# Decay limit moved behind the logarithm, and key distances multiplied by squared rates ahead of the loop

### What is the reference?

```python
p_ = softmax(where(mask, scores, -1e+32)) * mask
distcum = cumsum(p_, axis=-1)
disttotal = p_.sum(-1, keepdims=True)
pos = abs(idx[:, None] - idx[None, :])
dist = sqrt(clip((disttotal - distcum) * pos, 0.0))
gamma = -softplus(gammas)[None]                      # one rate per head
total_effect = clip(exp(dist * gamma), 1e-05, 100000.0)
scores = where(mask, scores * total_effect, -1e+32)
p = softmax(scores)
out = p @ v
```

### What does the change do?

The clip on POOL moves from before the logarithm to behind it. There the quantity is the logarithm of the normalised value, and if the distances were multiplied by the squared rate, the upper limit is one number for all rows, 2 ln(-ln 1e-5), and the lower one -100. So the clip takes two immediates and runs once per pair instead of once per unit, and waits for the logarithm. `most` and its multiplication on DVE go. Four tables `far` (one per pair of heads, 128 x 1024) hold distance times squared rate; POOL makes them before the loop, and its multiplication in the loop reads them in place of `pos`. The second exponential takes the scale -1.0 in place of a rate per row; the logarithm takes its bias as a number in place of a tile. The logarithm moves from 6 to 5 steps behind, the clip from 3 to 6, the root from 7 to 8.

```diff
-MAX, EXP, SCAN, FAR, CLIP = 1, 1, 2, 2, 3
-LOG, ROOT, EFFECT = 6, 7, 10
+MAX, EXP, SCAN, FAR, CLIP = 1, 1, 2, 2, 6
+LOG, ROOT, EFFECT = 5, 8, 10
-LN_FLOOR = math.log(1e-5)
+LN_LIMIT = 2 * math.log(-math.log(1e-5))
+LN_BELOW = -100.0
 # setup
-                dve.tensor_scalar(par[:, 0], e[:, 3], -1.0, None, ALU.mult).then_inc(sp, 1)
-                dve.reciprocal(e[:, 0], e[:, 3]).then_inc(sp, 1)
-                dve.wait_ge(sp, 3)
-                dve.scalar_tensor_tensor(par[:, 1], e[:, 0], LN_FLOOR ** 2, e[:, 0], ALU.mult, ALU.mult).then_inc(sp, 1)
+                dve.tensor_tensor(par[:], e[:, 3], e[:, 3], ALU.mult).then_inc(sp, 1)
 # attention, ACT
-                    act.wait_ge(sem("log"), m.n * NU + u + 2)
+                    act.wait_ge(sem("clipped"), m.n * (NU // 2) + u // 2 + 1)
                     act.activation(two(m, u), two(m, u), ACT.Exp, scale=0.5).then_inc(sem("root"), 1)
...
-                    act.activation(two(m, u), two(m, u), ACT.Exp, scale=rate(m)).then_inc(sem("effect"), 1)
+                    act.activation(two(m, u), two(m, u), ACT.Exp, scale=-1.0).then_inc(sem("effect"), 1)
...
+                    act.wait_ge(sem("rtot"), m.n * (NU // 2) + u // 2 + 1)
                     for v in (u, u + 1):
-                        act.wait_ge(sem("clipped"), m.n * NU + v + 1)
-                        act.activation(whole(m, v), whole(m, v), ACT.Ln, scale=rtot[:, m.p, COLUMN[v]:COLUMN[v] + 1], bias=tiny[:, 0:1]).then_inc(sem("log"), 1)
+                        act.wait_ge(sem("far"), m.n * NU + v + 1)
+                        act.activation(whole(m, v), whole(m, v), ACT.Ln, scale=rtot[:, m.p, COLUMN[v]:COLUMN[v] + 1], bias=TINY).then_inc(sem("log"), 1)
 # attention, DVE
-                        dve.reciprocal(rtot[:, m.p, u - 1:u + 1], totals(m, u - 1))
-                        dve.tensor_scalar(most[:, m.p, u - 1:u + 1], totals(m, u - 1), limit(m), None, ALU.mult).then_inc(sem("rtot"), 1)
+                        dve.reciprocal(rtot[:, m.p, u - 1:u + 1], totals(m, u - 1)).then_inc(sem("rtot"), 1)
 # attention, POOL
-                if m:
-                    pool.wait_ge(sem("far"), m.n * NU + u + 1)
-                    pool.wait_ge(sem("rtot"), m.n * (NU // 2) + u // 2 + 1)
-                    alone(pool, sem)
-                    pool.tensor_scalar(span(m, u), span(m, u), most[:, m.p, COLUMN[u]:COLUMN[u] + 1], 0.0, ALU.min, ALU.max).then_inc(sem("clipped"), 1)
+                if m and u % 2 == 0:
+                    pool.wait_ge(sem("log"), m.n * NU + u + 2)
+                    pool.tensor_scalar(two(m, u), two(m, u), LN_LIMIT, LN_BELOW, ALU.min, ALU.max).then_inc(sem("clipped"), 1)
...
-                    pool.tensor_tensor(span(m, u), span(m, u), pos[:, T - WIDTH[u]:T], ALU.mult).then_inc(sem("far"), 1)
+                    pool.tensor_tensor(span(m, u), span(m, u), far[:, m.s, T - WIDTH[u]:T], ALU.mult).then_inc(sem("far"), 1)
 # attention, POOL, before the loop
+                for s in range(HP):
+                    pool.tensor_scalar(far[:, s, :], pos[:], par[:, s:s + 1], 1.0, ALU.mult, ALU.mult).then_inc(sem("far_table"), 1)
+                pool.wait_ge(sem("far_table"), HP)
```

More of the change, by code:

```diff
@@ L55 @@
 FAR_OFF = 1e30
-CLEARED = 2 * (NU + sum(n > 0 for n in PAD)) + 3
+CLEARED = 2 * (NU + sum(n > 0 for n in PAD)) + 2
 TILES_BEHIND = 2
@@ L542, in attention_phase @@
         vals = [sb(f"vals{p}", [P, NB, G * VW]) for p in range(2)]
-        zero, tiny = sb("zero", [P, 1]), sb("tiny", [P, 1])
-        negmax, rtot, most, max2 = (sb(n, [P, 2, NU]) for n in ("negmax", "rtot", "most", "max2"))
+        zero = sb("zero", [P, 1])
+        negmax, rtot, max2 = (sb(n, [P, 2, NU]) for n in ("negmax", "rtot", "max2"))
+        far = sb("far", [P, HP, T])
         pt = [sb(f"pt{i}", [P, 512]) for i in range(NPT)]
@@ L573, in behind @@
             return xe[m.p][:, START[u]:START[u] + WIDTH[u]]
[L575 to L579, removed]
         def whole(m, u):
@@ L851, in _ @@
                 dve.memset(zero[:], 0.0).then_inc(sem("cleared"), 1)
-                dve.memset(tiny[:], TINY).then_inc(sem("cleared"), 1)
                 dve.memset(op[:], 0.0).then_inc(sem("cleared"), 1)
@@ L1219, in program @@
             "gam": c.enter_context(nc.sbuf_tensor("gam", [P, HP], F32)),
-            "par": c.enter_context(nc.sbuf_tensor("par", [P, 2, HP], F32)),
+            "par": c.enter_context(nc.sbuf_tensor("par", [P, HP], F32)),
             "fold": c.enter_context(nc.sbuf_tensor("fold", [P, 4, G * VW], F32)),
```

### Where does the old version spend its time?

One profiled execution on the slowest core, in us unless ns is written; L12 is line 12 of the kernel. 1 busy time (PEld: TensorE's weight loads), 2 busy tenths in 40 slices (PEclk: granted clock), 3 DMA queues, 4 the chain that ended last, 5 costly groups with the idle time before them and its releaser, 6 DMA issues. The chain is left out here.

```text
span 3954.5 us, 88254 instructions
## 1 busy us (share of the span) xinstructions
PE 3386.2 (86%) x31424; PEld 1782.8 (45%) x31424; DVE 3534.7 (89%) x6695; ACT 3282.0 (83%) x4919; POOL 2820.7 (71%) x3124
## 2 busy tenths in 40 slices
PE   6888838888888888888888888888888888888898
PEld 2333314444444444444444444444444444444443
DVE  5767759999999999999999999999999999997566
ACT  1222229999999999999999999999999999998344
POOL 0011028898889888889889888898988988887000
PEclk9999969999999999999999999999999999999899
DMA  3222210000000000000000000000000000000111
GB/s 103 57 59 64 58 40 15 18 16 17 16 17 16 16 16 16 17 16 17 18 19 19 18 16 17 17 16 17 16 17 16 17 16 17 17 18 12 46 46 38
DMA packets 98378, 101.77 MB, mean 26 GB/s; under 512 B 42432, under 2 KB 67392, under 8 KB 97472
## 3 DMA queue, kind: packets, MB, share of 16 engines
q1 hardware_dynamic: 97984, 96.66, 8.7%
HBM read 66.22 MB, written 30.41 MB: 24 GB/s over the span
## 5 line engine op out<-in xcount | busy, mean ns | idle before, releaser
L786 POOL TENSOR_TENSOR xe<-xe,pos 128x1024 f32<-128x1024 f32 (+15 forms) x1024 | 1323.1, 1292 | 112.9 <-DVE xe L760 108.9
L760 DVE TENSOR_TENSOR_SCAN xe<-s,zero 128x1024 f32<-128x1024 f32 (+15 forms) x1024 | 1310.9, 1280 | 6.9 <-ACT s L717 3.9
L606 PE MATMUL s<-ks,qs 96*64 96x512 bf16 (+7 forms) x6144 | 847.5, 338 | 314.4 <-DVE max L729 174.3
L781 POOL TENSOR_SCALAR xe<-xe,most 128x1024 f32<-128x1024 f32 (+15 forms) x1024 | 735.1, 718 | 240.1 <-DVE most L765 239.1
L712 ACT ACTIVATE xe<-xe,tiny,rtot 128x1025 f32<-128x1025 f32 (+15 forms) x1024 | 843.5, 917 | 0.0
L717 ACT ACTIVATE s<-s,negmax 128x1024 f32<-128x1024 f32 (+15 forms) x1024 | 777.5, 759 | 54.9 <-DVE negmax L751 54.8
L751 DVE TENSOR_REDUCE negmax<-s 128x1 f32<-128x1024 f32 (+15 forms) x1024 | 737.5, 720 | 67.6 <-PE s L608 59.6
L698 ACT ACTIVATE pt<-tp 128x512 f32<-128x512 f32 (+3 forms) x1536 | 780.8, 568 | 20.4 <-PE tp L660 20.2
L660 PE MATMUL tp<-ident,xe 128*128 128x128 f32 x4608 | 776.9, 279 | 0.0
L775 POOL TENSOR_SCALAR xe<-xe,max 128x1024 f32<-128x1024 f32 (+15 forms) x1024 | 741.2, 724 | 11.2 <-DVE max L729 11.2
L729 DVE CUSTOM_DVE_ANT_0 xe<-xe,s 128x1024 f32<-128x1024 f32 (+15 forms) x1024 | 720.9, 704 | 9.3 <-issue 4.9
(11 more groups left out here) (143 smaller groups left out, 2784.3 us busy)
## 6 DMA issues: line engine op xcount, KB each, us to landing
qs<-qk_parts SPq DMA_DIRECT2D x384, 48.0 KB
ks<-qk_parts SPq DMA_DIRECT2D x384, 48.0 KB
qk_parts<-part SPq DMA_DIRECT2D x96, 128.0 KB, 2.3
xT<-in_xT SPq DMA_DIRECT2D x32, 256.0 KB, 3.8
value_rows<-va SPq DMA_DIRECT2D x64, 72.0 KB, 1.6
vals<-value_rows SPq DMA_DIRECT2D x64, 72.0 KB, 1.8
attended_rows<-o SPq DMA_DIRECT2D x64, 72.0 KB, 1.6
os<-attended_rows SPq DMA_DIRECT2D x32, 144.0 KB, 3.0
```

The costliest lines, as they stand in the source:

```text
L606: pe.matmul(dst[g * R:(g + 1) * R, lo:hi], qs[m.p][g][:, q:q + R], ks[m.p][g][:, lo:hi], start=True, stop=hi < w)
L760: dve.tensor_tensor_scan(behind(m, u)[:, ::-1], s1[u % 2][:, 0:WIDTH[u]][:, ::-1], zero[:, 0:1].to_broadcast([P, WIDTH[u]]), 0.0, ALU.add, ...
L781: pool.tensor_scalar(span(m, u), span(m, u), most[:, m.p, COLUMN[u]:COLUMN[u] + 1], 0.0, ALU.min, ALU.max).then_inc(sem("clipped"), 1)
L786: pool.tensor_tensor(span(m, u), span(m, u), pos[:, T - WIDTH[u]:T], ALU.mult).then_inc(sem("far"), 1)
```

### How long did it take before?

| | |
|---|---|
| median of 3 runs | 3957.69 us (3949.4 to 3964.91) |
| the profiled execution | 3956.69 us, span 3954.5 us |
| DVE busy | 3534.7 us (89%) |
| PE busy | 3386.2 us (86%) |
| ACT busy | 3282.0 us (83%) |
| POOL busy | 2820.7 us (71%) |

### What did the forecast say?

The prediction took VectorE to bound the attention loop, with ScalarE the next limit. Its only counted term was 70 us saved by dropping the product on VectorE, giving 3888 us, with 3840 to 3940 holding it 8 times in 10.

### Did it help?

The edit hardly moved the run time (+0.32%).

| | kernel before | changed kernel |
|---|---|---|
| median of 20 runs each | 3962.42 us | 3973.61 us |
| ratio, 95% interval | | 1.0032 (1.0021 to 1.0043) |
| the profiled execution | 3956.69 us | 3994.08 us |
| DVE busy | 3534.7 us | 3497.4 us |
| ACT busy | 3282.0 us | 3189.0 us |

The change made the kernel slower, by 0.3%. The profiled execution of the changed kernel is the longest of its 20, so its waits may be shown somewhat too large. VectorE (DVE), ScalarE (ACT) and GpSimd (POOL) have less to do than before, and still the kernel takes longer.

A forecast was written before the change was run, and what follows sets the result against it.

The forecast's parts named there:

- the product that was to bring 70 us: VectorE's multiplication making `most`, once per pair: 0.26 us each, 133 us at most over 512 pairs, about half counted, 70 us.
- I take VectorE for the real limit: In the attention loop VectorE (973 of 1000 us busy) sets the pace; ScalarE's 987 hides waits, as its instructions overlap.
- ScalarE's cheaper operands: Second exponential on ScalarE with a number as scale: 1290 to 1201 ns, mostly overlapped, counted only as letting ScalarE keep up.
- estimate of 46 us for the decay's scale: ScalarE's second exponential, number instead of scale per row: 512 times 89 ns, 46 us, none of it counted.
- The strongest way to the other side: GpSimd's whole-pair clip delays subtraction, transposes and next scores 0.1 us per pair beyond VectorE's saving: about 4010 us; slower, chance 0.07.
- The four tables: GpSimd makes the `far` tables while it waits for its first scan, before the loop; counted at nothing.

### Why was the prediction wrong?

The prediction was 3888 us, faster; the kernel became 0.3% slower, 3973.61 against 3962.42 us.

**The main cause: the order of work on ScalarE that came with the change.** The change moved the logarithm from 6 to 5 steps behind the first scores and the root from 7 to 8, and that put the root exponential into the same step as the decay exponential and in front of it. The root takes 1.0 us from its start to the next one's, and by that much the decay ends later. VectorE's weighting of a wide unit reads the decay. Before, the decay ended 0.96 us ahead of it on average; after, 0.42 us, and in five of the eight widths about 0.2 us, the distance at the places where the weighting is seen to wait for it. With the two exchanged and nothing else, the changed kernel takes 3921.09 us, 0.9915 of the kernel before; against the changed kernel as it was, 1.0032, that is 1.2%, about 46 us (give or take 9). The wait of the weighting for the decay, 33.8 us in 2000 us of the loop, goes with the exchange; at 329 pairs in those 2000 us it comes to about 53 us in all 512 pairs, which is the size of what came back. The prediction went through what each operation costs and did not place the moved operations in ScalarE's order; the lags in the diff's first lines decided. With the order put right the time, 3921.09 us, lies within the predicted 3840 to 3940 us, but not by the predicted sum: the product that was to bring 70 us brings 4 alone, and work that the sum counted at nothing has to go with it, as shown below.

**"I take VectorE for the real limit": wrong.** Before, both engines were full, ScalarE at 987 us of 1000 and VectorE at 973. The prediction set ScalarE's share aside because at one place (2009.59 us) the wide exponential began 0.04 us behind the maximum that it reads. One pair further on the maximum of 832 columns ends at 2014.12 + 1.02 = 2015.14 us, and its exponential starts at 2015.48, when ScalarE has come to it. VectorE's maximum there, in the kernel before:

```profile
2014.12 1.02 DVE L751 TENSOR_REDUCE negmax<-s 128x1 f32<-128x832 f32 x1
```

ScalarE from 2014 us on; every instruction starts before the one ahead of it has ended:

```profile
2014.47 1.20 ACT L703 ACTIVATE xe<-xe 128x1090 f32<-128x1090 f32 x1
2015.48 1.02 ACT L717 ACTIVATE s<-s,negmax 128x832 f32<-128x832 f32 x1
2016.31 0.59 ACT L698 ACTIVATE pt<-tp 128x384 f32<-128x384 f32 x1
2016.68 1.31 ACT L707 ACTIVATE xe<-xe,par 128x1090 f32<-128x1090 f32 x1
2017.78 1.67 ACT L712 ACTIVATE xe<-xe,tiny,rtot 128x961 f32<-128x961 f32 x2
```

In 2000 us ScalarE waited 17.0 us for maxima and 8.0 us for transposes. Waits hidden by the overlap add little: the wide exponential stands behind the root, and over the 334 pairs in those 2000 us it starts 1.08 us after the root's start on average, where 1.00 us is the median; that is some 26 us in 2000, with the 17.0 us in it. The whole list of waits, not one place, told whether ScalarE was full.

**The product that made the limit, counted at 70 us: worth 4 us.** Taken out alone, it left 3952.57 us, 0.9989 of the kernel before. VectorE's busy time fell from 973 to 961 of 1000, and ScalarE's rose from 987 to 991. The step that failed is that time saved on VectorE shortens the loop, while ScalarE was as full. The price itself was less wrong: the prediction took 0.26 us from the product's start to the next operation's, from one place, 133 us in 512 pairs. Over the 334 pairs from 1000 to 3000 us it is 0.21 us on average, 108 us in 512 pairs, but unevenly: 0.12 us in the median and about 0.6 us in one pair of eight. In the kernel before on VectorE:

```profile
2015.72 0.72 DVE L765 TENSOR_SCALAR most<-xe,par 128x2 f32<-128x2 f32 x1
2016.35 0.61 DVE L729 CUSTOM_DVE_ANT_0 xe<-xe,s 128x448 f32<-128x448 f32 x1
...
2021.93 0.21 DVE L765 TENSOR_SCALAR most<-xe,par 128x2 f32<-128x2 f32 x1
2022.05 0.68 DVE L729 CUSTOM_DVE_ANT_0 xe<-xe,s 128x512 f32<-128x512 f32 x1
```

**ScalarE's cheaper operands, counted at nothing by themselves: worth 11 us alone, and needed for the rest.** With the logarithm's bias and the decay's scale as numbers in the kernel before, it took 3947.39 us, 0.9972; together with the product removed 3932.26 us, 0.9933, 27 us less. Two engines that were about equally full had to be relieved together here, though 27 us is only just clear of 4 and 11 us by the intervals. With the order put right the whole change takes 0.9915; the order of the root and the decay took more than all of that. The prediction's estimate of 46 us for the decay's scale left out the logarithm's bias, which has twice as many instructions. The cost of such an operand is known to the Trainium skill: "ScalarE: Activation LUTs", section "What ACT_TABLE_LOAD costs", gives about 93 ns for each scale or bias that is read per partition. The traces agree: from the start of the decay to the start of the next instruction it took 1.10 us before (2016.68 to 2017.78) and 1.01 us after, and over all pairs from 1000 to 3000 us 1.09 and 1.00 us on average:

```profile
2017.63 1.11 ACT L700 ACTIVATE xe<-xe 128x1090 f32<-128x1090 f32 x1
2018.64 0.34 ACT L711 ACTIVATE s<-s,negmax 128x128 f32<-128x128 f32 x1
```

**The strongest way to the other side named the wrong engine.** It was to be GpSimd's clip of a whole pair, pushing back the subtraction and the transposes. The clip stayed where it was in the kernel with the exchange, and 46 us came back; VectorE's wait for scores there, 29.6 us in 2000 us, is that of the kernel before, 28.2. The four tables, counted at nothing, cost nothing that shows: GpSimd starts them between 543.0 and 546.2 us, 1.12 us each, and its first multiplication that reads them at 566.8. What the prediction had right is that an operation that arrives later on a filled engine can cost more than the work saved.

**What stays open.** The new lags alone (logarithm 5 and root 8 steps behind), in the kernel before, cost 5.1% (4160.12 us), four times what the same order cost in the changed kernel. There VectorE waited 42.6 us for the decay and 100.2 us for the first scores, TensorE waited 257.0 us for VectorE against 153.5, and its mean granted clock was 0.93 instead of 0.98. That ScalarE had no room left for the shift fits, but which of the later inputs and the lower clock made the scores late was not tried.

### What carries over to other kernels?

When operations move by steps in a software pipeline, write down each engine's order within a step before and after, and ask of each result who reads it next and how much slack it has; that decided here by 46 us, more than removing the work brought. Where two engines are both nearly full, relieving one alone can give almost nothing (4 and 11 us here), and both together more than the sum (27 us). Whether a full engine hides waits is to be read from its whole list of waits, not from one place.

### What was not expected of the hardware?

The same instruction can have records of different length on ScalarE. The root exponential is the same in both kernels, with numbers as operands; its records are 1201 ns long on average before and 1118 ns after. What sets the length was not tried. Its cost did not change: before, from its start at 2014.47 to the next at 2015.48 it is 1.01 us, and after, from 2016.63 to 2017.63, 1.00 us. Where instructions overlap, the distance between starts is to be used for a sum, not the length of a record.
